# Edge counts kept in 16 bits and transposed by DMA; both products of a chosen tile behind the next tile's sums

## What was changed

The count rows are stored in DRAM as 16-bit numbers, two to a 4-byte word, so a row is half as long. Both turns of the counts are transposing DMAs (`dma_start_transpose`): SP issues those of the aggregation, ACT those of the chosen tiles; DVE converts the result to f32r. In a chosen tile PE transposes own rows and sum of the tile before, then makes this tile's sums, and then both products of the tile before. In the feed-forward part the weight blocks are transposed four at a time, after the gate, up and down products, and the ring of PSUM banks starts at another bank.

```diff
-AROW = NP + 16
+HALF = NP // 2
+AROW = HALF + 16
...
-PREP_BANKS = (3, 4, 6, 7)
+PREP_BANKS = (6, 7, 3, 4)
...
-    AT = here("AT", [P, NT, NP], I16)
+    AT = here("AT", [P, NT, NT, P], I16)
...
+        def counts_rows(i):                                   # SP, aggregation
+            sp.dma_start_transpose(counts_of(rows16[i % 2]).rearrange("p (a n) -> p a n", n=P),
+                                   AT[:, i, :, :].rearrange("p a n -> p (a n)")).then_inc(rt_in[i % 2], 16)
         sp.wait_ge(S["o_pe"], NT)
+        sp.wait_ge(S["at_ready"], 1)
+        counts_rows(0)
+        counts_rows(1)
         first_weights(0)
...
         for i in range(NT):
             sp.wait_ge(S["ar_made"], i + 1)
-            sp.dma_start(counts[i * P:(i + 1) * P, :], astage[i % 2][:, :]).then_inc(t_out[i % 2], 16)
+            sp.dma_start(counts[i * P:(i + 1) * P, :], rows16[i % 2][:, :]).then_inc(t_out[i % 2], 16)
+            if 1 <= i < NT - 1:
+                sp.wait_ge(t_out[(i + 1) % 2], 16 * ((i + 1) // 2))
+                counts_rows(i + 1)
...
         def next_counts(g, taken):                            # POOL
-            pool.wait_ge(S["cv_pe"], g + 2)
+            pool.wait_ge(S["cv_d"], g + 2)
...
-        def counts_high(g):                                   # ACT
-            act.wait_ge(S["cv_pe"], g + 1)
-            for bank, a, n in counts_banks()[0:2]:
-                last = act.activation(conv[:, a:a + n, :], bank.rearrange("p (a n) -> p a n", n=P), ACT.Copy)
-            last.then_inc(S["cv_h"], 1)
+        def counts_columns(g):
+            if not (isinstance(g, int) and g == 0):
+                act.wait_ge(S["cv_d"], g)
+            wait_first(act, "ar_in", g * 16 + 16)
+            act.dma_start_transpose(cols16[:, :, :], counts_of(arow)).then_inc(S["cv_in"], 16)
...
         def chosen_tile(g, first):                            # ACT
+            if not first:
+                rows_back(g - 1)
+            counts_columns(g + 1)
             act.wait_ge(S["ag2_pe"], g + 1)
             act.wait_ge(S["meta_ok"], g + 1)
             act.activation(agr[:, :], B[2][:, :], ACT.Copy, scale=metas[0][:, 0:1]).then_inc(S["ag2_s"], 1)
-            counts_high(g + 1)
-            if not first:
-                own_high(g - 1)
-            act.wait_ge(S["agt_pe"], g + 1)
-            act.activation(agt[0][:, :, :], bank4(3), ACT.Copy).then_inc(S["agt_h"], 1)
...
-            dve.wait_ge(S["ar_pe"], i + 1)                    # DVE, aggregation
...
-            link(dve.tensor_reduce(inv_nat[:, i:i + 1], rows[:, 0:NP], AX.X, ALU.add))
+            dve.wait_ge(rt_in[i % 2], 16 * (i // 2 + 1))
+            link(dve.tensor_reduce(inv_nat[:, i:i + 1], counts_of(rows), AX.X, ALU.add))
...
+        def counts_taken(g):                                  # DVE, after the scaled sum of tile g - 1
+            if not (isinstance(g, int) and g == 0):
+                dve.wait_ge(S["ag2_pe"], g)
+            wait_first(dve, "cv_in", g * 16 + 16)
...
+            dve.tensor_copy(conv[:, :, :], cols16[:, :, :]).then_inc(S["cv_d"], 1)
...
             for i in range(NT):                               # PE, first layer of an expert
+                if i == 0 and e > 0:
+                    own_transposed(tiles_before(pe, count, e) - 1)
+                    sum_transposed(tiles_before(pe, count, e) - 1)
                 first_layer(e, i)
                 if i == 0 and e > 0:
-                    own_transposed(tiles_before(pe, count, e) - 1)
                     summed_product(tiles_before(pe, count, e) - 1, e - 1)
                     own_product(tiles_before(pe, count, e) - 1)
...
             def chosen_tile(g, first):                        # PE
-                pe.wait_ge(S["cv_h"], g + 1)
+                if not first:
+                    own_transposed(g - 1)
+                    sum_transposed(g - 1)
                 pe.wait_ge(S["cv_d"], g + 1)
...
-                counts_back(g + 1)
                 if not first:
-                    own_transposed(g - 1)
                     summed_product(g - 1, e)
-                pe.wait_ge(S["ag2_s"], g + 2)
-                for k in range(KD):
-                    last = pe.transpose(B[3][:, cols(k)], agr[:, cols(k)], ident[:, :])
-                last.then_inc(S["agt_pe"], 1)
-                if not first:
                     own_product(g - 1)
...
         for i in range(NT):                                   # PE, aggregation
-            if i == 0:
-                pe.wait_ge(S["conv_done"], 1)
-            else:
-                count_rows(i)
+            pe.wait_ge(S["conv_done"], i + 1)
...
                 split_product(B[half][:, :], xt,              # PE, feed-forward tile
                               [lambda k, w=w: w[:, bass.ds(par, 1), k, half * FF:(half + 1) * FF]
-                               .rearrange("p o n -> p (o n)") for w in GUW],
-                              lambda k: block(half * KD + k)).then_inc(S[done], 1)
-                block(half * KD + KD - 1)
+                               .rearrange("p o n -> p (o n)") for w in GUW]).then_inc(S[done], 1)
+                blocks(half)
...
-            down(g, lambda k: block(2 * KD + k))
+            down(g)
+            blocks(2)
```

More of the change, by code:

```diff
@@ L301, in program @@
     t_out = [sem(f"t_out{i}") for i in range(2)]
+    rt_in = [sem(f"rt_in{i}") for i in range(2)]
     raw_in = [sem(f"raw_in{i}") for i in range(WB // RB)]
@@ L345, in chosen_tiles, with counts_of @@
                 eng.reg_add(count, count, 1)
-    def counts_banks():
-        return [(B[5][:, :], 0, 4), (B[6][:, :], 4, 4), (B[7][:, 0:2 * P], 8, 2)]
+    def counts_of(row):
+        return row[:, 0:HALF].bitcast(I16)
     def routed_tile(eng, count):
@@ L401, in _ @@
         sp.dma_start(out[DUMP:DUMP + P, :], fill[:, 0:D]).then_inc(S["f_filled"], 16)
-        for r0, c0, c1, t in [(NP, 0, D, counts), (NP, D, 2 * D, counts), (NP, 2 * D, AROW, counts), (NP, 0, D, hidden)]:
+        for r0, c0, c1, t in [(NP, 0, D, counts), (NP, D, AROW, counts), (NP, 0, D, hidden)]:
             sp.dma_start(t[r0:ROWS, c0:c1], fill[0:ROWS - NP, 0:c1 - c0]).then_inc(S["gs_fill"], 16)
@@ L857, in _ @@
                 act.wait_ge(S["at_done"], 12)
-            act.activation(aconv[i][:, :, :], AT[:, :, cols(i)], ACT.Copy).then_inc(S["conv_done"], 1)
+            act.activation(aconv[i][:, :, :], AT[:, i, :, :], ACT.Copy).then_inc(S["conv_done"], 1)
         for i in range(NT):
[L860 to L865, removed]
             if i >= 2:
@@ L902, in _ @@
                 u = e * NT + i
+                if e > 0 and i == 0:
+                    rows_back(tiles_before(act, count, e) - 1)
                 if u + 2 < GE * NT:
@@ L919, in _ @@
             chosen_tiles(act, count, e, n, chosen_tile, next_weights)
-        own_high(tiles_before(act, count, GE) - 1)
+        rows_back(tiles_before(act, count, GE) - 1)
         for q in range(WB):
@@ L1209, in windows_done @@
                 dve.reg_mov(more, 1)
[L1210 to L1222, removed]
+                with dve.Fori(0, NT) as i:
+                    for q in range(P // WIN):
+                        w = i * (P // WIN) + q
+                        at = dve.value_load(bounds_i[0:1, bass.ds(w + NW, 1)], min_val=VISITS, max_val=ETP - 1)
+                        end = dve.value_load(bounds_i[0:1, bass.ds(w + 2 * NW, 1)], min_val=VISITS, max_val=ETP - 1)
+                        with dve.If(end > at):
+                            with dve.Fori(at, end) as t:
+                                m = dve.snap(more, min_val=1, max_val=NW * ET)
+                                one_hots(0, 0, bass.ds(t, 1), bass.ds(w, 1)).then_inc(S["lhot_ready"], 1)
+                                dve.wait_ge(S["long_pe"], m)
+                                part = AT[:, bass.ds(i, 1), :, q * WIN:(q + 1) * WIN].rearrange("p o a w -> p (o a) w")
+                                dve.tensor_tensor(part, part, B[6][:, 0:WC].rearrange("p (a w) -> p a w", a=NT), ALU.add)\
+                                    .then_inc(S["long_done"], 1)
+                                dve.wait_ge(S["long_done"], m)
+                                dve.reg_add(more, more, 1)
             dve.sem_inc(S["at_ready"], 1)
@@ L1383, in _ @@
                 u = e * NT + i
+                if e > 0 and i == 0:
+                    rows_rest(tiles_before(dve, count, e) - 1)
                 dve.wait_ge(S["l1_pe"], u + 1)
@@ L1494, in tile @@
             dve.tensor_tensor(hid[:, :], ug[:, :], B[1][:, :], ALU.mult).then_inc(S["hid_done"], 1)
-            blocks(7)
+            blocks(4, 5, 6, 7)
             dve.wait_ge(S["xt_h"], g + 2)
@@ L1748, in _ @@
             output_rows(i)
[L1751 to L1763, removed]
-                pe.wait_ge(S["conv_l"], i + 1)
-                for a in range(NT):
-                    last = one(aconv_low, a, False)
-                if i == 0:
-                    last.then_inc(S["ag_low_pe"], 1)
```

(33 more changed lines are left out.)

107 lines of the change are left out of this document (38 added, 69 removed).

## The computation

```python
xn = layernorm(x)
# GNN: 4 experts of 2 SAGE layers, each row uses 2 of the 4
inv_deg = where(deg > 0, 1 / maximum(deg, 1), 0)
def sage_conv(h, W_l, b_l, W_r):
    aggr = segment_sum(h[src], dst, n) * inv_deg
    return aggr @ W_l + b_l + h @ W_r
# each expert: h = relu(sage_conv(relu(sage_conv(xn, ...)), ...)); out = sum over the 2 chosen of gate * h
x = x + gnn + linear_attention(xn)        # 8 heads of 64
x = x + swiglu_ffn(layernorm(x))          # 1 shared expert, top 3 of 16 routed experts, each 512 -> 2 x 512 -> 512
```

## Where the time went without the edit

| | us |
|---|---|
| median of 3 runs | 1321.81 (1321.18 to 1322.32) |
| the profiled execution | 1326.99 |
| its span in the profile | 1324.9 |
| PE busy | 1239.1 (94% of the span) |
| DVE busy | 703.5 (53%) |
| ACT busy | 438.6 (33%) |
| POOL busy | 232.6 (18%) |
| PE's part of the chain that ended last | 57% |
| DMA's part of that chain | 7% |

### One profiled run, no edit

One profiled execution on the slowest core, in us unless ns is written; L12 is line 12 of the kernel. 1 busy time (PEld: TensorE's weight loads), 2 busy tenths in 40 slices (PEclk: granted clock), 3 DMA queues, 4 the chain that ended last, 5 costly groups with the idle time before them and its releaser, 6 DMA issues.

```text
span 1324.9 us, 20410 instructions
## 1 busy us (share of the span) xinstructions
PE 1239.1 (94%) x6004; PEld 966.9 (73%) x6005; DVE 703.5 (53%) x1921; ACT 438.6 (33%) x785; POOL 232.6 (18%) x286
## 2 busy tenths in 40 slices
PE   4999988989999999999999998799999999999994
PEld 3554455777788887888788877587788888888883
DVE  6778864547453364246333524575554455447552
ACT  3233314245243243224322323322342243225331
POOL 2000010006003102310332023216411111110111
PEclk9999998989999999999999999799999999999998
DMA  9600000163434415442544154118653255337522
GB/s 352 240 1 1 0 33 0 49 208 115 137 123 109 140 53 167 101 126 68 149 103 139 48 175 105 54 25 267 192 172 65 56 143 139 60 58 230 141 48 32
DMA packets 72212, 146.63 MB, mean 111 GB/s; under 512 B 11826, under 2 KB 12560, under 8 KB 72148
## 3 DMA queue, kind: packets, MB, share of 16 engines
q1 hardware_dynamic: 54468, 99.41, 21.6%
q0 software_dynamic: 17680, 46.43, 15.9%
HBM read 87.15 MB, written 58.67 MB: 110 GB/s over the span
## 4 chain that ended last, share of the span: by engine, by line
PE 57%; DMA 7%; DVE 5%; issue 3%; POOL 2%; ACT 1%; DVEq 0%; SPq 0%; POOLq 0%; ACTq 0%
PE B L1992 19%; PE B L1844 16%; PE B L1851 7%; PE B L1775 5%; PE B L1928 3%; DMA arow<-counts,idxA 2%; PE B L1875 2%; DMA xg<-slots 2%; DMA out_rows<-y,y_tok 1%; PE B L1973 1%; POOL slots L716 1%; PE B L2034 1%; PE B L1613 1%; PE B L1868 1%; PE B L1915 0%
## 5 line engine op out<-in xcount | busy, mean ns | idle before, releaser
L1992 PE MATMUL B<-GUWH,xtH 128*128 (+1 forms) x344 | 142.8, 415 | 0.8 <-DVE xtL L1431 0.8
L1992 PE MATMUL B<-GUWH,xtL 128*128 (+1 forms) x344 | 134.6, 391 | 0.0
L1992 PE MATMUL B<-GUWL,xtH 128*128 (+1 forms) x344 | 133.9, 389 | 0.0
L723 POOL DMA_INDIRECT out_rows<-y,y_tok x44 | 68.8, 1564 | 362.5 <-ACT y L967 352.9
L1775 PE MATMUL B<-GH,conv 128*128 128x512 f32 x210 | 82.2, 392 | 3.0 <-ACT conv L850 3.0
L1120 DVE TENSOR_SCALAR key<-iota_key,keyT,neg_win 128x320 bf16<-128x320 int16 x240 | 84.9, 354 | 0.0
L1775 PE MATMUL B<-GL,conv 128*128 128x512 f32 x210 | 81.9, 390 | 0.0
L844 ACT ACTIVATE hsXH<-XT 128x512 fp32r<-128x512 f32 x40 | 25.2, 631 | 161.1 <-PE B L1844 159.2
L1992 PE MATMUL B<-DNWH,htH 128*128 x176 | 75.0, 426 | 1.7 <-DVE htL L1431 1.7
L1992 PEld LDWEIGHTS B<-GUWH,xtL 128*128 128x128 f32 x344 | 64.5, 188 | 14.0
L967 ACT ACTIVATE y<-B,y_gate 128x512 f32<-128x512 f32 x44 | 30.3, 689 | 132.2 <-DVEq L1461 106.0
(11 more groups left out here) (374 smaller groups left out, 2791.9 us busy)
## 6 DMA issues: line engine op xcount, KB each, us to landing
raw<-in_L_ffn_expert_gate_up SPq DMA_DIRECT2D x16, 1024.0 KB, 5.2
slots<-fill SPq DMA_DIRECT2D x5, 2112.0 KB, 19.8
hidden<-tr SPq DMA_DIRECT2D x40, 256.0 KB, 2.0
xg<-slots SPq DMA_DIRECT2D x34, 264.0 KB, 2.7
raw<-in_L_ffn_expert_down SPq DMA_DIRECT2D x8, 1024.0 KB, 5.8
counts<-astage SPq DMA_DIRECT2D x10, 648.0 KB, 3.2
W1R<-in_L_gnn_Wr SPq DMA_DIRECT2D x4, 1024.0 KB, 6.1
W1R<-in_L_gnn_Wl SPq DMA_DIRECT2D x4, 1024.0 KB, 8.3
```

Source lines behind the costliest of these rows:

```text
L723: pool.indirect_dma_start(out=out, out_offset=bass.IndirectOffsetOnAxis(ap=y_tok[:, 0:1], axis=0), in_=y[:, :], in_offset=None, compute_op ...
L1992: last = pe.matmul(bank, rows[a][:, k, :], weights[b](k), start=k == 0 and n == 0, stop=k == KD - 1 and n == 2)
```

## Forecast, written ahead of the run

The prediction took TensorE to bound the kernel where the change acts; chosen tiles 23 us, aggregation -2, weight blocks 1 and expert ends -2 summed to 20 us gained, so 1302 us, range 1279 to 1330 us.

## Measured

New time over old: 1.1051, so slower.

| | before | changed |
|---|---|---|
| median, runs of the same series (us) | 1322.07 (4 runs) | 1463.48 (4 runs, 1453.12 to 1465.72) |
| ratio, 95% interval | 1 | 1.1051 (1.1021 to 1.1082) |
| the profiled execution's span (us) | 1324.9 | 1462.6 |
| PE busy (us) | 1239.1 | 1257.8 |
| granted clock over the span | 0.983 | 0.921 |

The kernel became slower by 10.5%. PE has 320 matmuls fewer to issue, and is still busy for longer: it works at a lower granted clock (0.921 against 0.983).

What follows compares the result with a forecast made beforehand.

Steps and rivals of the forecast that it cites:

- 10.9 us of work for PE: Middle chosen tile: 12.0 us less about 1.09 us of count transposes, the time the new chain must fit in.
- one chain of counts: Chosen tiles, one tile's counts to the next: gather at most 4.6 us, conversion 1.7, leaving 4.6 for the transposing DMA.
- 23 us would be gained: Chosen tiles: taking ten count transposes off TensorE in each of 21 tiles gives 23 us.
- the forecast's main fear: Chosen tiles and aggregation: the transposing DMA, priced by no row, estimated at 3 to 6 us.
- way to a slower kernel: Transposing DMA takes 8 us: chosen tile 14.3, aggregation tile 10, kernel near 1370 or 1340 us; slower by over 0.2%: 0.20.
- The conversion: Chosen tiles, VectorE: converting 1280 columns of counts, estimated at 1.7 us from 691 ns for 512.
- The aggregation: Before the first layer: transposing DMA and reduction one after the other, near 7 us a tile; a loss of 2 us allowed.
- The weight blocks by fours: Feed-forward part: transposing weight blocks four at a time saves 1 us of TensorE's 3.9 us idle before 432 transposes.
- The expert ends: Ends of experts, where the sum's transpose now directly follows its sums: lose about 2 us.
- the 20 us forecast: Whole kernel: net gain 23 - 2 + 1 - 2 = 20 us, so 1302 us.

## Looking back

### Why the prediction was wrong

**The step that failed** was the list of what a chosen tile waits for. The forecast took 10.9 us of work for PE and one chain of counts (gather, transposing DMA, conversion), found that the chain just fits, and concluded that 23 us would be gained. It never asked when the own rows arrive. The own rows are fetched by an indirect DMA (a gather) that GpSimd issues after the gather of the next tile's counts. In a middle tile it goes out 5.6 us after the end of the tile's sums, as it did before (5.5 us). But the change moves the transposes that need it from behind the next tile's sums to ahead of them: from 13.1 us after the sums to 5.4 us. So PE waits for this gather at every tile. At an expert's first tile the gather is late as well: it stands behind a wait for a conversion that waits for a transposing DMA, and went out 12 us after the sums instead of 5.7.

**Main cause, with its number.** PE sat idle for 116.5 us before the own rows' transposes (1.5 us before the change). With the two gathers exchanged on GpSimd and nothing else touched, the kernel took 1342.06 us instead of 1463.48, and a middle tile 10.88 us instead of 17.16. The main part of the loss does not need the transposing DMAs: the new order alone, with the counts still turned by TensorE, took 1420.78 us, and 1337.22 with the gather first. Left where they stood before, behind the sums, the own rows' transposes gave 1350.76 us with the rest of the change.

**The slow clock multiplies it.** Behind a gap of 3.35 us in a middle tile the granted clock is 0.50, the 1.2 GHz level, for about 4 us of the next sums. These then take 6.6 us instead of 4.6, and the transposes of own rows and sum 1.6 instead of 0.8. Gap and slow work together are 6.1 of the 6.3 us that such a tile is longer than with the gathers exchanged. The Trainium skill, page "TensorE: Matmul & The Clock Gate", section "Part 1: The HAM clock gate (the "warmup" mystery)", has idle time drop the engine to 1.2 GHz and sustained work bring it back; the 0.50 behind these gaps agrees.

**The transposing DMA** was the forecast's main fear, priced at 3 to 6 us with 8 us as the way to a slower kernel. It landed in 3.8 us in the median, and issued twice per tile it added only 9 us. So in the middle tiles it was priced rightly and is not the cause. It has a share elsewhere: the change takes 43 us more than the new order without the transposing DMAs (1463.48 against 1420.78 us). By stage 10.8 us of this stand before the first layer and 39.3 us in the stage with the chosen tiles. At the experts' first tiles this DMA, beside 2 MB of weights, holds the conversion and so the own rows' gather: PE's long gaps there are 28 us longer in sum (15.5 us at three experts instead of 8). In a middle tile the 1.1 us of count transposes that PE was spared mostly became idle time before the own rows (3.35 us instead of 2.5). The sum in the forecast's own way to a slower kernel does not come out either: 2.3 us in each of 21 tiles and 3 us in each of ten aggregation tiles are 78 us, so near 1400 us and not 1370, and with half the tiles near 1376 and not 1340. The Trainium skill, page "VectorE: DVE Perf Modes", section "The three transpose paths", gives 1309 ns for one 128x128 bf16 block by DMA, which for ten, one by one, would make an estimate of 13 us; ten blocks of 16-bit integers in one DMA landed in 3.8 us here.

**The conversion** was sized at 1.7 us from a float32 operation and measured 0.83 us; this made the chain shorter. In a middle tile it was not what PE waited for.

**The aggregation** was forecast to lose 2 us, at near 7 us a tile. The mechanism was right: tiles follow each other by 6.7 to 8.3 us, row sum after transposing DMA. It lost 9.3 us, because the third transposing DMA was only issued when the first write had landed, 11.9 us after its issue, behind the weights and the rows of x. That this stage "should keep almost nothing" held only for that order of issue: with each transposing DMA issued as soon as its buffer's write had landed the first layer began at 323.0 us, and with four buffers at 315.9, against 331.2 in the kernel before.

**The weight blocks by fours** were given 1 us of the 3.9 us of idle time before them. Alone they made the kernel 5 us faster (1320.03 against 1325.22): nearly all of that idle time went (0.5 us left). By start times the transposes themselves cost the same in runs of sixteen as in runs of four.

**The expert ends** were given 2 us and cost far more. With the gathers exchanged and the aggregation mended, the kernel still took 1332.48 us, though a middle tile was as short as forecast. At each expert's first tile the own rows have only just been stored, the transposing DMA meets 2 MB of weights (10.4 us in place of 3.8), and the split of the sum stands behind eight weight splits (waits of up to 4.5 us). Mended one after the other, each wait handed part of its time to the next, and the kernel ended at 1312.82 us, ratio 0.9908 (0.9888 to 0.9928).

**About half of the 20 us forecast is there in that last version, but not by the forecast's mechanism.** By stage, in the traces, the part up to the first layer became 13.7 us shorter, where a loss of 2 us was forecast (some 3 us of this may be chance: kernels with this stage unchanged began the first layer between 327.9 and 331.2 us). The stage with the chosen tiles, where 23 us should have been gained, is 3.0 us longer than before: its middle tiles each save 1.1 us, and the second tile of each expert and the first layer of the first expert lose it again. The rest of the kernel is 2.8 us shorter. What would free the chosen tiles was not tried further; the remaining waits are for the conversion (10.4 us in 5 waits) and for the low half of the own rows (9.4 us in 6).

### What to carry to other kernels

When an order of work is changed on one engine, list every input of the moved step and read from the trace when each is issued on its own engine, not only the inputs that the change is about; here one gather whose rows had landed about 4 us before they were needed became the wait of every tile. An in-order engine that issues DMAs should take the one with the earliest need first, and none behind a wait that it doesn't need. Work that an iteration hands over to the next one passes everything that stands between the two, so look at the first iteration and at the boundary by themselves.

### What the hardware showed beyond that

- A transposing DMA of 128x1280 16-bit numbers within SBUF takes its queue 1.4 us in the median to issue and lands in 3.8 us in the median (3.4 at least). Issued 1 us after 2 MB of weights on another queue it held its own queue for 3.4 us and landed after 10.4 us. The Trainium skill, page "DMA: Bandwidth & Descriptors", section "Issuing engines are not separate DMA queues", says that all queues share the same 16 engines; these numbers agree.
- Float32 transposes of 128x128 on TensorE, by start times at the high clock: a run of sixteen takes 1.75 us, a run of four 0.35 us, and the matmul behind a run 0.09 us more than one behind a matmul. The duration sum of 432 of them is 52.8 us in runs of sixteen and 64.4 in runs of four; that difference is not time.
- Idle gaps of 2.3 to 2.8 us before own rows' transposes, in tiles of 14.7 to 16.3 us, were followed by sums at the 1.2 GHz pace in eight of 13 cases, gaps of 3.2 to 3.5 us in all.
- VectorE converts 1280 columns of 16-bit integers in 0.83 us, but needs 1.49 us to sum them along the row.
